# Maxima of the windowed attention: masked by TensorE and taken by one VectorE instruction per bank, with other steps at other places

## The edit

In a0 every S bank is treated as a1's banks of several heads are: the score products of the heads, a 512-column product of the identity with the mask into the same bank, and one VectorE reduction over the bank. In a1 the S steps are as before. Beside that, places move: in a0 the output steps ("back", "out", "add"), the router's gates, the two fetches of expert weights, and the indirect stores ("scatter"), which were 0.014 of a turn apart and are 0.055 apart, each waiting on ScalarE's exponentials up to its place; in a1 the mixings, gathers, norms, transposes, projections and the bias ("shift").

```diff
         if 0 <= o < B:
-            out += [(0.02, ("flip", o, NG - 1)), (0.04, ("scale", o, NG - 1)), (0.065, ("back", o, 0)),
-                    (0.08, ("back", o, 1)), (0.10, ("out", o, 0)), (0.12, ("out", o, 1)), (0.13, ("add", o, 0)),
-                    (0.145, ("add", o, 1))]
+            out += [(0.02, ("flip", o, NG - 1)), (0.04, ("scale", o, NG - 1)), (0.085, ("back", o, 0)),
+                    (0.10, ("back", o, 1)), (0.12, ("out", o, 0)), (0.14, ("out", o, 1)), (0.15, ("add", o, 0)),
+                    (0.165, ("add", o, 1))]
...
-                out += [(0.15, ("y", o)), (0.50, ("turn2", o, 0)), (0.52, ("turn2", o, 1)), (0.58, ("score", o)),
-                        (0.66, ("exp2", o)), (0.79, ("place", o))]
-                out += [(0.615 + 0.0175 * k, ("gates", o, k)) for k in range(20)]
+                out += [(0.17, ("y", o)), (0.54, ("turn2", o, 0)), (0.56, ("turn2", o, 1)), (0.64, ("score", o)),
+                        (0.736, ("exp2", o)), (0.842, ("place", o))]
+                out += [(0.70 + 0.0142 * k, ("gates", o, k)) for k in range(20)]
...
         if routed and 0 <= i - 2 < B:
-            out += [(0.115 + 0.014 * k, ("scatter", i - 2, k)) for k in range(2 * NT)]
+            out += [(0.20 + 0.055 * k, ("scatter", i - 2, k)) for k in range(2 * NT)]
...
-            out += [..., (0.54, ("minus", s, 0, 0)), (0.68, ("minus", s, 0, 1))]
+            out += [..., (0.575 if mixed else 0.505, ("minus", s, 0, 0)), (0.68, ("minus", s, 0, 1))]
-        for n, at in ((m, -0.5),) * (m == 0) + ((m + 1, 0.55 if routed else 0.435),) * (0 <= m + 1 < B):
-            out.append((at, ("load", n)))
+        for n, back in ((m, 1), (m + 1, 0)):
+            if not 0 <= n < B or n == m and m and not mixed:
+                continue
             if mixed:
+                steps = [(0.455, ("load", n)), (1.15, ("aggr", n))]
                 for t in range(NT):
-                    out += [(at - 0.165 + 0.025 * t, ("gather", n, 0, t)), (at + 0.125 + 0.02 * t, ("mix", n, 0, t)),
-                            (at + 0.135 + 0.025 * t, ("gather", n, 1, t)), (at + 0.285 + 0.02 * t, ("mix", n, 1, t)),
-                            (at + 0.365 + 0.02 * t, ("stats", n, t))]
-                out.append((at + 0.465, ("aggr", n)))
+                    steps += [(0.66 + 0.025 * t, ("gather", n, 0, t)), (0.83 + 0.03 * t, ("mix", n, 0, t)),
+                              (0.85 + 0.03 * t, ("gather", n, 1, t)), (1.0 + 0.025 * t, ("mix", n, 1, t)),
+                              (1.085 + 0.015 * t, ("stats", n, t))]
...
         if biases and 0 <= m < B:
-            out.append((0.50, ("shift", m)))
+            out.append((0.76, ("shift", m)))
...
-            out += [(0.03 + 0.02 * t, ("norm", m, t)) for t in range(NT)]
-            out += [(0.18 if mixed else 0.20, ("turn", m, 0)), (0.195 if mixed else 0.215, ("turn", m, 1))]
+            out += [(0.165 + 0.01 * t if mixed else 0.03 + 0.02 * t, ("norm", m, t)) for t in range(NT)]
+            out += [(0.21 if mixed else 0.20, ("turn", m, 0)), (0.225 if mixed else 0.215, ("turn", m, 1))]
             for a in range(2):
-                p = 0.24 + 0.19 * a if mixed else 0.27 + 0.13 * a
+                p = 0.265 + 0.18 * a if mixed else 0.27 + 0.13 * a
...
+    exps_before = {st: sum(other[0] == "T" for other in order[:n]) for n, st in enumerate(order) if st[0] == "scatter"}
...
+                    pool.wait_ge(exp_done, exps_before[st])
                     pool.indirect_dma_start(
...
-                    whole = not window and per > 1
+                    whole = per > 1
                     if whole:
                         last = nc.vector.tensor_reduce(nmax[:, qb, g * HG + h:g * HG + h + per],
...
-                    whole = not window and per > 1
+                    whole = per > 1
...
                     if whole:
-                        last = mask_it(out[:, 0:per * w].rearrange("p (h w) -> p h w", h=per)[:, :, w - P:],
-                                       smask[:, T - P:T].unsqueeze(1).broadcast_to([P, per, P]))
+                        set_by = w if window else P
+                        last = mask_it(out[:, 0:per * w].rearrange("p (h w) -> p h w", h=per)[:, :, w - set_by:],
+                                       smask[:, T - set_by:T].unsqueeze(1).broadcast_to([P, per, set_by]))
```

More of the change, by code:

```diff
@@ L150, in turn @@
         if 0 <= i < B:
-            out += [(0.05, ("minus", i, 1, 0)), (0.205, ("minus", i, 1, 1))]
+            out += [(0.05, ("minus", i, 1, 0)), (0.19, ("minus", i, 1, 1))]
             main = main_steps(i)
@@ L167, in turn @@
+            out += [(0.18 + 0.015 * t, ("stats2", o, t)) for t in range(NT)] + [(0.235, ("aggr2", o))]
             if routed:
                 out += [(0.28 + 0.02 * t, ("norm2", o, t)) for t in range(NT)]
-                out += [(0.15, ("y", o)), (0.50, ("turn2", o, 0)), (0.52, ("turn2", o, 1)), (0.58, ("score", o)),
-                        (0.66, ("exp2", o)), (0.79, ("place", o))]
-                out += [(0.615 + 0.0175 * k, ("gates", o, k)) for k in range(20)]
-            else:
-                out += [(0.235 + 0.015 * t, ("norm2", o, t)) for t in range(NT)]
-                out += [(0.31, ("turn2", o, 0)), (0.325, ("turn2", o, 1)), (0.37, ("last", o, 0)), (0.385, ("last", o, 1)),
-                        (0.40, ("final", o, 0)), (0.415, ("final", o, 1)), (0.42, ("y", o))]
+                out += [(0.17, ("y", o)), (0.54, ("turn2", o, 0)), (0.56, ("turn2", o, 1)), (0.64, ("score", o)),
+                        (0.736, ("exp2", o)), (0.842, ("place", o))]
+                out += [(0.70 + 0.0142 * k, ("gates", o, k)) for k in range(20)]
+            else:
+                out += [(0.255 + 0.015 * t, ("norm2", o, t)) for t in range(NT)]
+                out += [(0.33, ("turn2", o, 0)), (0.345, ("turn2", o, 1)), (0.39, ("last", o, 0)), (0.405, ("last", o, 1)),
+                        (0.42, ("final", o, 0)), (0.435, ("final", o, 1)), (0.44, ("y", o))]
@@ L176, in turn @@
         if routed and 0 <= i - 2 < B:
-            out += [(0.115 + 0.014 * k, ("scatter", i - 2, k)) for k in range(2 * NT)]
+            out += [(0.20 + 0.055 * k, ("scatter", i - 2, k)) for k in range(2 * NT)]
         if routed:
-            for j, at in ((2 * i, 0.06), (2 * i + 1, 0.40)):
+            for j, at in ((2 * i, 0.16), (2 * i + 1, 0.37)):
                 if 0 <= j < NE * NW // WCOLS:
-                    out += [(at, ("fetch", j)), (at + 0.2, ("high", j)), (at + 0.21 + j % 2 * 0.02, ("rest", j)),
-                            (at + 0.24 + j % 2 * 0.05, ("keep", j))]
+                    out += [(at, ("fetch", j)), (at + 0.08, ("high", j)), (at + 0.09, ("rest", j)), (at + 0.14, ("keep", j))]
@@ L187, in turn @@
             out += [(lo + (hi - lo) * (k + 0.5) / NS, ("S", s, k // NSG, k % NSG)) for k in range(NS)]
-            out += [(0.01, ("v", s)), (0.035, ("vcopy", s, 0)), (0.055, ("vcopy", s, 1)), (0.54, ("minus", s, 0, 0)), (0.68, ("minus", s, 0, 1))]
-        for n, at in ((m, -0.5),) * (m == 0) + ((m + 1, 0.55 if routed else 0.435),) * (0 <= m + 1 < B):
-            out.append((at, ("load", n)))
+            out += [(0.01, ("v", s)), (0.035, ("vcopy", s, 0)), (0.055, ("vcopy", s, 1)), (0.575 if mixed else 0.505, ("minus", s, 0, 0)), (0.68, ("minus", s, 0, 1))]
+        for n, back in ((m, 1), (m + 1, 0)):
+            if not 0 <= n < B or n == m and m and not mixed:
+                continue
             if mixed:
+                steps = [(0.455, ("load", n)), (1.15, ("aggr", n))]
                 for t in range(NT):
-                    out += [(at - 0.165 + 0.025 * t, ("gather", n, 0, t)), (at + 0.125 + 0.02 * t, ("mix", n, 0, t)),
-                            (at + 0.135 + 0.025 * t, ("gather", n, 1, t)), (at + 0.285 + 0.02 * t, ("mix", n, 1, t)),
-                            (at + 0.365 + 0.02 * t, ("stats", n, t))]
-                out.append((at + 0.465, ("aggr", n)))
-            else:
-                out += [(at + 0.25 + 0.02 * t, ("stats", n, t)) for t in range(NT)] + [(at + 0.33, ("aggr", n))]
+                    steps += [(0.66 + 0.025 * t, ("gather", n, 0, t)), (0.83 + 0.03 * t, ("mix", n, 0, t)),
+                              (0.85 + 0.03 * t, ("gather", n, 1, t)), (1.0 + 0.025 * t, ("mix", n, 1, t)),
+                              (1.085 + 0.015 * t, ("stats", n, t))]
+            else:
+                steps = [(0.55, ("load", n)), (0.88, ("aggr", n))] + [(0.80 + 0.02 * t, ("stats", n, t)) for t in range(NT)]
+            out += [(at - back, st) for at, st in steps if n == 0 and back or n and int(at) == back]
         if biases and 0 <= m < B:
-            out.append((0.50, ("shift", m)))
+            out.append((0.76, ("shift", m)))
         if biases and m == 0:
@@ L205, in turn @@
         if 0 <= m < B:
-            out += [(0.03 + 0.02 * t, ("norm", m, t)) for t in range(NT)]
-            out += [(0.18 if mixed else 0.20, ("turn", m, 0)), (0.195 if mixed else 0.215, ("turn", m, 1))]
```

(6 more changed lines are left out.)

## The program it belongs to

```python
x = x + windowed_attention(layernorm(x))   # a query sees itself and the 127 keys before it
x = x + experts(layernorm(x))              # top 2 of 8 experts, silu-gated
x = x + causal_attention(layernorm(x))     # rotary tables with scales, biases
x = x + x_ternary(layernorm(x))            # as below
# in both attentions:
scores = jnp.where(allowed, einsum('bhqd,bhkd->bhqk', q, k) / norm, -jnp.inf)
weights = softmax(scores)
out = einsum('bhqk,bhkd->bhqd', weights, v)
# last part:
scale = max(mean(abs(w)), 1e-5)
y = einsum('bsi,oi->bso', x, clip(round(w / scale), -1, 1) * scale)
```

## The kernel as it stood

| what | value |
|---|---|
| median of 3 runs | 2995.73 us |
| profiled execution: its own time, its span | 2994.54 us, 2992.8 us |
| mean granted clock of TensorE | 0.929 |
| busy share: PE, PE weight loads, DVE, ACT, POOL | 84%, 57%, 61%, 46%, 31% |
| 400 to 900 us (a0), per 100 us: PE busy, DVE busy, granted clock | 87.62 to 91.30 us, 70.86 to 78.45 us, 0.93 to 0.95 |
| 2100 to 2300 us (a1): PE busy, DVE busy, granted clock | 169.81 us, 135.56 us, 0.95 |
| 2100 to 2700 us: PE's waits before L1088 for DVE's L879 and L874 | 43.7 us and 10.1 us |
| DVE reduction of a bank, L874, 128x2 out of 128x512 | 682 ns |

### Profiler output for the unedited kernel

The page is one execution under the profiler, slowest core; times in us unless marked ns, Lnnn a source line. Parts: engine busy times, 40 slices in busy tenths (PEclk is TensorE's granted clock), DMA queues, the critical chain, the costliest instruction groups (busy, mean ns, idle before and its releaser), DMA issues. The chain is left out here.

```text
span 2992.8 us, 51310 instructions
## 1 busy us (share of the span) xinstructions
PE 2525.7 (84%) x17745; PEld 1714.5 (57%) x17918; DVE 1825.6 (61%) x5704; ACT 1377.3 (46%) x2419; POOL 925.3 (31%) x863
## 2 busy tenths in 40 slices
PE   3788888888898399999999925888888888888897
PEld 2455555555555288888888823444444444444454
DVE  3777867877785344444444426666666666666651
ACT  2455555555555133333333311555555555555554
POOL 3445445545542200000000044333333333343300
PEclk8899999999999699999999966999999999999998
DMA  4665765676452677777777535434333444444320
GB/s 128 205 192 182 227 199 186 194 221 192 151 168 74 201 249 250 244 254 254 240 253 259 197 121 160 121 114 114 117 114 114 117 119 119 118 128 119 100 72 15
DMA packets 261846, 493.73 MB, mean 165 GB/s; under 512 B 25608, under 2 KB 192904, under 8 KB 251656
## 3 DMA queue, kind: packets, MB, share of 16 engines
q1 hardware_dynamic: 243736, 437.07, 47.0%
q0 software_dynamic: 17904, 54.02, 5.3%
HBM read 301.48 MB, written 188.35 MB: 164 GB/s over the span
## 5 line engine op out<-in xcount | busy, mean ns | idle before, releaser
L625 ACT ACTIVATE a_pr<-a_bank 128x512 f32<-128x512 f32 (+1 forms) x1152 | 642.2, 573 | 666.2 <-PE a_bank L991 515.1
L879 DVE CUSTOM_DVE_ANT_0 a_junk<-a_bank,a_smask 128x256 bf16<-128x256 f32 (+3 forms) x1536 | 656.3, 461 | 379.8 <-PE a_bank L1088 377.7
L1088 PE MATMUL a_bank<-a_kst,a_qst 96*128 96x256 bf16 (+3 forms) x2048 | 457.6, 297 | 178.0 <-DVE a_nmax L879 123.6
L1114 PE MATMUL a_bank<-a_qst,a_kst 98*128 98x256 bf16 (+3 forms) x2048 | 439.3, 291 | 18.5 <-ACT a_pr L625 16.6
L1088 PEld LDWEIGHTS a_bank<-a_kst,a_qst 96*128 96x128 bf16 x2048 | 165.8, 100 | 432.1 <-DVE a_nmax L879 228.5
L1389 PE MATMUL e_bank<-e_xh,e_w 128*128 128x512 f32 x1248 | 391.0, 394 | 1.4 <-DVE e_xl L1370 1.4
L1132 PE MATMUL a_bank<-a_pr,a_va 128*32 128x256 f32 (+3 forms) x4096 | 354.3, 421 | 37.5 <-ACT a_pr L625 30.5
L991 PE MATMUL a_bank<-a_mask,a_identb 128*128 128x128 bf16 (+2 forms) x979 | 286.6, 293 | 0.0
L1114 PEld LDWEIGHTS a_bank<-a_qst,a_kst 98*128 98x128 bf16 x2048 | 183.7, 101 | 137.7 <-ACT a_pr L625 64.1
L1389 PEld LDWEIGHTS e_bank<-e_xh,e_w 128*128 128x128 f32 x1248 | 229.5, 189 | 48.8 <-DVE e_xl L1370 1.8
L1389 PE MATMUL e_bank<-e_xl,e_w 128*128 128x512 f32 x624 | 246.4, 395 | 0.0
(11 more groups left out here) (171 smaller groups left out, 4642.9 us busy)
## 6 DMA issues: line engine op xcount, KB each, us to landing
e_w<-ws_dram SPq DMA_DIRECT2D x39, 2048.0 KB, 9.4
a_parts_dram<-a_parts SPq DMA_DIRECT2D x224, 256.0 KB, 3.7
a_qst<-a_parts_dram SPq DMA_DIRECT2D x128, 384.0 KB, 7.0
a_kst<-a_parts_dram SPq DMA_DIRECT2D x128, 384.0 KB, 8.3
e_w<-ws_dram SPq DMA_DIRECT2D x39, 1024.0 KB, 6.2
a_parts_dram<-a_parts SPq DMA_DIRECT2D x32, 768.0 KB, 3.7
ws_dram<-a_ws SPq DMA_DIRECT2D x24, 1024.0 KB, 5.0
e_xg<-xs SPq DMA_DIRECT2D x39, 512.0 KB, 7.1
```

The source lines that it names most:

```text
L625: nc.scalar.activation(pr[b][:, h:h + per, :], TB_[at % 2][:, 0:per * w].rearrange("p (h w) -> p h w", h=per), ACT.Exp, scale=scale).then_ ...
L879: last = nc.vector.tensor_tensor_reduce(junk[:, at % 2, j * w:(j + 1) * w], SB_[at % 2][:, j * w:(j + 1) * w], smask[:, T - w:T], scale=-1 ...
L1088: last = nc.tensor.matmul(out[:, j * w:(j + 1) * w], q[0:ROWS, hh, qb * P:(qb + 1) * P], k[0:ROWS, hh, k0:k0 + w], start=not whole or j == ...
L1114: nc.tensor.matmul(out[:, j * w:(j + 1) * w], k[0:AUG, hh, b * P:(b + 1) * P], q[0:AUG, hh, q0:q0 + w], start=(j == 0), stop=False, skip_g ...
```

## On the chip

The edit cost 1.4% of the run time.

| | before | after |
|---|---|---|
| median | 2998.2 us (8 runs) | 3041.0 us (7 runs) |
| range | 2994.19 to 3003.65 us | 3036.24 to 3051.76 us |
| profiled execution: its own time, its span | 2994.54, 2992.8 us | 3042.61, 3040.9 us |
| mean granted clock of TensorE | 0.929 | 0.941 |

The ratio is 1.0143, with a 95% interval of 1.0126 to 1.016: slower by 43 us.

The account below looks back on a forecast made before the run. The prediction took TensorE, 88 to 91% busy, to set the pace in the first attention. From 2996 us it added 62 for the mask products net of waits and subtracted 15 and 12 for new places: about 3031 us, range 2965 to 3090.

Parts of the forecast that it names:

- The price of the mask products: First attention: 28 mask products of 0.22 us add 6.2 us of TensorE per turn; net of relieved waits, 62 us over 16 turns.
- The relief of VectorE: First attention: one reduction per bank saves VectorE some 10 us per turn; TensorE gains only its maxima waits, 2.3 us per turn.
- 15 us credited for the first attention's new places: First attention: later "back" steps can relieve a TensorE wait of 1.4 us per turn; with the gates' new places, 15 us gained.
- 12 us credited in the second attention: Second attention: TensorE waits 6.4 us per turn for the maxima; moved mixings shift VectorE's load without shrinking it, gaining 12 us.
- The chain from mixing to norm: Second attention: mixings at other places leave a tighter chain from mix to norm; no separate size given beside the 12 us credit.
- The spread stores lie off the path: First attention: the indirect stores, now spread further apart, are off the path; no time was counted for them.
- The strongest way to a faster kernel: Second attention's maxima waits halve (51 us), first recovers 40 us more TensorE idle time: about 2967 us; chance of faster 0.29.

## Afterwards

### Why the forecast held, and why its sum did not

The forecast was 3031 us, slower; 3041.0 us were measured, 43 us or 1.43% more than before. The direction and the size were right. The terms were not: they erred in both directions and met near the truth, so the agreement of the sum is luck.

The main cause of the measured outcome is the later place of the second attention's gathers and mixings: with these steps, their loads and their statistics alone early again the kernel took 3004.05 us, 37 us less, 34.0 us of them in the traced length of the second attention. Of these 34.0 us, 18.8 us are TensorE's busy time for as many records (1012.8 to 994.0 us), at a granted clock of 0.93 instead of 0.91, and 15.2 us its idle time; why the clock differs is open. The other parts, each measured: the mask on TensorE with the single reduction, at the old places, +9 us (3006.9 us, ratio 1.0038); the first attention's new places on top, +16 to 20 us (3026.65 us with the second attention's places as before); the second attention's places, +15 us net, which are the 37 us less some 22 us that its other new places gain (3026.65 to 3004.05 us, also at a higher clock: 0.97 instead of 0.95 from 2100 to 2700 us, with TensorE's listed waits the same, 80.7 and 80.6 us).

- **The price of the mask products**, 6.2 us of TensorE a turn (one sequence's share of the pipeline, some 58 us) and 62 us net of the waits for the maxima, with all of it taken to reach the end: this step failed in size. The spacing was about right: in the trace after the next start comes 0.21 to 0.22 us behind a mask product, or 0.31 us where the product of probabilities and values (PV) follows. But the products alone, with VectorE as before, lengthened the first attention by 13.7 us and the kernel to 3012.24 us (ratio 1.0062). TensorE was not full in the sense the sum took: from 400 to 900 us its listed waits fell from 48.7 to 27.6 us, 2.5 us for each of the 8.5 turns, and the granted clock rose from 0.94 to 0.99 of 2.4 GHz, which over a turn of 58 us is some 2.9 us. An estimate from those rows: 6.2 - 2.5 - 2.9 = 0.8 us a turn, 13 us in 16 turns. The stretch's busy share before (88 to 91%) was read as one clock's worth of work; the clock column beside it, 0.93 to 0.95, said that part of it ran at the lower level, where the next start behind such a product came 0.43 us later instead of 0.22 us.
- **The relief of VectorE**, credited with the whole wait for the maxima, 2.3 us a turn or 37 us: too large. The reduction alone, without the mask, gave 5 us (2993.0 us, ratio 0.9982), and TensorE's wait for the maxima stayed at 17.9 us of 19.6 us. Added to the mask products it gave 5 us as well (3012.24 to 3006.9 us). The saving itself was misread: the forecast added a head's two records, 416 and 82 ns, to about 1.0 us a bank of two heads and to 10 us a turn, but these records overlap. In the trace before, a bank of two heads is done 0.76 us after it was begun, against 0.68 us for the one reduction, and with the reduction alone VectorE's busy time with the maxima fell from 190.3 to 165.6 us in 500, about 3 us a turn. What else of VectorE's queue held these waits was not isolated.
- **15 us credited for the first attention's new places**: wrong in sign, they cost 16 to 20 us. The wait they were to relieve, for the turned back rows, went from 12.3 us to 9.6 us in 500, and stood at 10.5 us with the maxima's change at the old places already; but TensorE then waited 10.3 us for exponentials and 6.8 us for ScalarE's copies of the sums, lines that with the maxima's change at the old places were absent or small (2.9 us). In all, its listed waits were 39.3 us, against 26.8 us at the old places. ScalarE, in the same stretch, waited 36.7 us for GpSimd's rotated rows before its second split, against 2.4 us at the old places. No single group explains it: the indirect stores put back alone gave 3047.73 us, the router's steps 3050.06, the weight fetches 3040.99, the output steps 3055.43 us. That the order of several groups together is at fault is argued from these four, not shown.
- **12 us credited in the second attention**, for the mixings and other steps at new places: wrong in sign. The chain from mixing to norm was named, and then priced at less than the relief. The relief came as hoped, TensorE's waits for the maxima halved (53.8 to 27.7 us in 600), but the transposes then waited 27.4 us for the normalised rows, VectorE waited 41.1 us for gathered rows, and the gathers, issued beside the store of the projections and the loads of the stacks, took 6.3 us to land instead of 2.8 us. The forecast had looked at the places of the mixings and not at which transfers the gathers would meet. These waits of the stretch from 2100 to 2700 us do not add up to the loss, though: TensorE's listed waits there were 86.9 us before and 83.0 us after. Of the 16.6 us by which the second attention grew, 9.0 us had gone by its first product PV, which started 139.4 us into the stage before and 148.4 us after.
- **The spread stores lie off the path**: held. Put back they gave no time (3047.73 us).
- **The strongest way to a faster kernel**, as the forecast saw it, assumed that the second attention's waits for the maxima halve and the kernel becomes faster. The halving came, the gain did not: a wait that shrinks is no gain until the one that replaces it, and the clock, are known.

### What to carry to other kernels

Price a move between engines by what the receiving engine's waits can absorb and by the granted clock beside its busy share, not by the added columns alone: here 98 us of added matmul spacing cost 14 us. When steps only change places, look at what the moved transfers will stand beside and at the next consumer in line, since a wait removed in one row came back in another, and read the granted clock beside the waits: with the second attention's gathers early, TensorE's listed waits were 81 instead of 83 us in 600, and the stage was 34 us shorter. Read an instruction's price from the distance of the starts on every engine: the forecast did so for TensorE's mask product and not for VectorE's maxima. And test terms one by one even when the total is right: here the mask, forecast at +62 us and measured at +9 us, and the places, forecast at -27 us and measured at +31 to 35 us, were off by some 50 and 60 us and cancelled.

### What the runs showed of the hardware

The granted clock of a stretch rose when TensorE got more work: in 400 to 900 us it was 0.94 before and 0.95 with the single reduction alone, but 0.99 with the mask products alone and 1.00 with both (1 is 2.4 GHz, 0.5 is 1.2 GHz). Before it rose the engine had waits of 48.7 us in those 500 us; with the mask products it had 27.6 us. The sum of the waits alone does not tell the clock: it was 0.99 with 39.3 us of waits in the kernel after, and 0.97 with 32.7 us when the output steps were put back.

What the lower level costs shows in the trace before: a mask product in a stretch at 0.5 (480.9 to 487.7 us) has the next start 0.43 us behind it, where one at full clock has it 0.22 us behind.

```profile
486.81 0.63 PE L991 MATMUL a_bank<-a_mask,a_identb 128*128 128x512 bf16 x1
487.24 0.62 PE L1114 MATMUL a_bank<-a_qst,a_kst 98*128 98x256 bf16 x2
```

VectorE's maxima with an accumulator overlap in the trace: the next instruction started 0.34 us behind one whose record lasts 0.41 us, together with the read of the accumulator, of 0.08 us.

An indirect gather's landing (median of all) more than doubled with its place in the turn, from 2.8 to 6.3 us, and fell back to 2.8 us when the gathers and mixings were moved back.

Some matmul records are missing, and unevenly: from 400 to 900 us the trace before holds 182 records of the transposed scores' mask, where its weight loads count 242. An idle PE in such a trace is not always idle, so the waits that the trace names bear more than the gaps.
